# Layer 3 of a graph network: 104 message columns made on the chip from gathered node rows, in place of 52 from picked ones

## The diff under test

Layer 3 now makes 104 columns, eight to a batch in 13 batches, none to two in a chunk from the tenth chunk on. Their node rows are no longer picked by one-hot products: a copy of X is stored to device memory (`x3_tab`), and in the relation stage GpSimd gathers the 104 columns of node rows into the buffer XG. In the edge stage ScalarE doubles a batch's rows, TensorE turns them into PSUM (XT8), and VectorE masks them by the type modulo 32: 16 masks of 1,024 columns, with two codes in the upper and lower partitions. A product has 128 result rows, the weights of code c and those of code c + 32 side by side (W2), two products of 512 columns for a mask; on taking the sum, the half that the type doesn't belong to is set to zero (UPPER), and the turn back adds the halves by a product with two stacked identities (TWO). The masks are spread over the first 88 chunks. The edge weights EW lie in one bank and are refilled every 64 chunks.

```diff
+BATCHES3 = 13
+MASKS = RELS // 4
+MASKED_CHUNKS = 88
+LAST_MASK = [MASKED_CHUNKS * (i + 1) // BATCHES3 - 1 for i in range(BATCHES3)]
...
+        made[t] = min(left, 2 if left > 4 else 1)
...
+        def project_relations(WHI, WLO, SRC_X, XG, xg_in):
...
+                        pool.wait_ge(src_in, 16)
+                        pool.wait_ge(x_stored, 16)
+                        for j, (t, c) in enumerate(MADE_COLS):
+                            at = t * C + c
+                            pool.indirect_dma_start(
+                                out=XG[:, j, :], out_offset=None, in_=x3_tab,
+                                in_offset=bass.IndirectOffsetOnAxis(ap=SRC_X[:, at:at + 1], axis=0),
+                            ).then_inc(xg_in, 16)
...
+                        sp.dma_start(x3_tab.rearrange("(p k) f -> p k f", k=K), X[:, :, :]).then_inc(x_stored, 16)
+                        sp.dma_start(SRC_X[:, :], src).then_inc(src_in, 16)
...
+        def edges_3(WHI, WLO, XG, xg_in):
...
-                            e.gather(pool, t, C - picks3(t), REL, e.scanned)
+                            e.gather(pool, t, C - MADE_IN[t], REL, e.scanned)
...
-                            for k in FIFTHS[q]:
-                                for piece in range(3):
-                                    ins = nc.tensor.matmul(PICK[i % 2][:, :],
-                                                           XP[N, k, piece, :, :].rearrange("p a f -> p (a f)"),
-                                                           HOT[i % 2][N, k, :], start=(k == 0 and piece == 0),
-                                                           stop=(k == K - 1 and piece == 2))
...
-                                nc.tensor.matmul(MADE[0:64, :], W2[:, r, :], XM[r % 4], start=(r == 0),
-                                                 stop=(r == RELS // 2 - 1)).then_inc(used, 1)
+                        def turn(i):
+                            wait(pe, doubled, i + 1)
+                            wait(pe, masked, MASKS * i)
+                            for q in range(8):
+                                ins = nc.tensor.transpose(XT8[:, q * P:(q + 1) * P],
+                                                          X2[:, q, :, :].rearrange("p a f -> p (a f)"), IDENT[:, :])
+                            ins.then_inc(x_turned, 1)
+
+                        def multiply(i, c):
+                            wait(pe, masked, MASKS * i + c + 1)
+                            for h in range(2):
+                                ins = nc.tensor.matmul(MADE[:, h * 512:(h + 1) * 512],
+                                                       W2[:, c, :, :].rearrange("p b f -> p (b f)"),
+                                                       XM[c % 4][:, h * 512:(h + 1) * 512], start=(c == 0),
+                                                       stop=(c == MASKS - 1))
+                            ins.then_inc(used, 1)
...
+                            for q in range(8):
+                                ins = nc.tensor.matmul(BACK[:, q * 64:(q + 1) * 64], TURNED[:, q * P:(q + 1) * P],
+                                                       TWO[:, :], start=True, stop=True)
...
+                        for i in range(BATCHES3):
+                            for c in range(MASKS):
+                                if c == 12 and i + 1 < BATCHES3:
+                                    turn(i + 1)
+                                multiply(i, c)
+                                if c == 2 and i >= 1:
+                                    turn_back(i - 1)
...
+                        wait(act, xg_in, 16 * 8 * BATCHES3)
+                        double(0)
+                        double(1)
...
-                                for k in FIFTHS[q]:
-                                    ins = nc.vector.tensor_scalar(HOT[i % 2][N, k, :], ID16[i % 2][N, :],
-                                                                  NODE_F[N, k:k + 1], None, ALU.is_equal)
...
+                        def mask(j):
+                            i, c = divmod(j, MASKS)
+                            wait(v, coded, i + 1)
+                            wait(v, x_turned, i + 1)
+                            wait(v, used, j - 3)
+                            nc.vector.scalar_tensor_tensor(out=XM[c % 4][:, :], in0=CODE[i % 2][:, :],
+                                                           scalar=CODE_OF_F[:, c:c + 1], in1=XT8[:, :],
+                                                           op0=ALU.is_equal, op1=ALU.mult).then_inc(masked, 1)
+
+                        def take(i):
+                            wait(v, used, MASKS * (i + 1))
+                            wait(v, turned_back, i)
+                            nc.vector.scalar_tensor_tensor(out=TURNED[:, :], in0=UPPER[i % 2][:, :],
+                                                           scalar=CODE_OF_F[:, 0:1], in1=MADE[:, :],
+                                                           op0=ALU.is_equal, op1=ALU.mult).then_inc(taken, 1)
...
+                            for i in range(BATCHES3):
+                                if t == LAST_MASK[i] + 1:
+                                    take(i)
+                                    if i + 2 < BATCHES3:
+                                        read_types(i + 2)
+                            for j in range(MASKS_AT[t], MASKS_AT[t + 1]):
+                                mask(j)
```

More of the change, by code:

```diff
@@ L54, with masks_before, columns_made @@
 assert len(PICKED) == 8 * BATCHES
[L57 to L69, removed]
+BATCHES3 = 13
+MASKS = RELS // 4
+MASKED_CHUNKS = 88
+LAST_MASK = [MASKED_CHUNKS * (i + 1) // BATCHES3 - 1 for i in range(BATCHES3)]
+def masks_before(t):
+    i = sum(last < t for last in LAST_MASK)
+    if i == BATCHES3:
+        return MASKS * BATCHES3
+    begin = LAST_MASK[i - 1] + 1 if i else 0
+    return MASKS * i + MASKS * (t - begin) // (LAST_MASK[i] + 1 - begin)
+MASKS_AT = [masks_before(t) for t in range(NCH + 1)]
+def columns_made():
+    made, left = [0] * NCH, 0
+    for t in range(NCH):
+        left += 8 * LAST_MASK.count(t - 4)
+        made[t] = min(left, 2 if left > 4 else 1)
+        left -= made[t]
+    return made
+MADE_IN = columns_made()
+MADE_COLS = [(t, c) for t in range(NCH) for c in range(C - MADE_IN[t], C)]
+MADE_AT = [sum(MADE_IN[:t]) for t in range(NCH + 1)]
+ROWS3_AT = [sum(C - MADE_IN[q] for q in range(t % 4, t + 1, 4)) for t in range(NCH)]
+assert len(MADE_COLS) == 8 * BATCHES3
 assert NP * K == NODES and NCH % 2 == 0 and EPAD >= EDGES
@@ L83, with graph_kernel @@
 V_ALL = 64 * len(V_NAMES)
-def graph_kernel(nc, x, dst_shifted, src, ea16t, ea64t, ea9t, etype, ew, src8, src4, type4, w64, we8, cfix, w1, w2, b1, b2, wout, vecs, basis,
+def graph_kernel(nc, x, dst_shifted, src, ea16t, ea64t, ea9t, etype, ew, src8, type8, w64, we8, cfix, w1, w2, b1, b2, wout, vecs, basis,
                  out):
@@ L100, in graph_kernel @@
     relidx = dram("relidx", [P, J], I32)
+    x3_tab = dram("x3_tab", [NPAD, 64])
     spread = dram("spread", [EPAD, 64])
@@ L534, in _ @@
                         sp.wait_ge(spread_zeroed, 16 * BLANKS)
-        def project_relations(WHI, WLO):
+        def project_relations(WHI, WLO, SRC_X, XG, xg_in):
             with ExitStack() as ctx:
@@ L553, in project_relations @@
                 res_done, res_copied = s("res_done"), s("res_copied")
+                src_in, x_stored = s("src_in"), s("x_stored")
                 rel_v = rel_tab.rearrange("(p k r) f -> k p (r f)", k=K, r=RELS)
@@ L1388, in _ @@
                         all_chunks(step)
-        def edges_3(WHI, WLO):
+        def edges_3(WHI, WLO, XG, xg_in):
             with ExitStack() as ctx:
@@ L1394, in edges_3 @@
                 REL, rel_in = sb("REL", [P, J], I32, ctx), e.sem("rel_in")
-                EW_IN = sb("EW_IN", [P, J], F32, ctx)
-                EW = ctx.enter_context(nc.psum_tensor(unique("EW"), [P, 1024], F32))
+                EW_IN, EW = sb("EW_IN", [P, J], F32, ctx), e.bank("EW")
                 ew_in, ew_turned = e.sem("ew_in"), e.sem("ew_turned")
-                XP = sb("XP", [P, K, 3, 2, 64], BF16, ctx)
-                W2 = sb("W2", [P, RELS // 2, 64], F32, ctx)
-                NODE, NODE_F = sb("NODE", [P, K], I32, ctx), sb("NODE_F", [P, K], F32, ctx)
@@ L1402, in edges_3 @@
[L1402 to L1415, removed]
@@ L1416, in edges_3 @@
-                numbered, x_high, x_rest, x_middle, pieces = (e.sem("numbered"), e.sem("x_high"), e.sem("x_rest"),
-                                                              e.sem("x_middle"), e.sem("pieces"))
-                narrowed, typed, compared, read = e.sem("narrowed"), e.sem("typed"), e.sem("compared"), e.sem("read")
+                W2 = sb("W2", [P, MASKS, 2, 64], F32, ctx)
+                TWO = sb("TWO", [P, 64], F32, ctx)
+                CODE_OF, CODE_OF_F = sb("CODE_OF", [P, MASKS], I32, ctx), sb("CODE_OF_F", [P, MASKS], F32, ctx)
@@ new lines, in edges_3 @@
+                TYPE8 = e.pair("TYPE8", [P, 8 * P], I32)
```

(190 more changed lines are left out.)

## The computation

```python
def _L3_gnn_ref(node_feats, src, dst, etype, norm, basis, comp, bias, res_w, res_b, gamma, beta):
    W = jnp.einsum('rb,bio->rio', comp, basis)
    msg = node_feats[src] * norm
    seg = etype.astype(jnp.int32) * N + dst
    s = jax.ops.segment_sum(msg, seg, num_segments=R * N)
    s = s.reshape(R, N, -1)
    h = jnp.einsum('rni,rio->no', s, W) + bias
    h = jax.nn.relu(h)
    res = jax.nn.relu(node_feats @ res_w.T + res_b)
    y = h + res
    mean = jnp.mean(y, axis=0)
    var = jnp.var(y, axis=0)
    return (y - mean) * jax.lax.rsqrt(var + BN_EPS) * gamma + beta
```

## Where the time went without the edit

| what | value |
|---|---|
| median of 3 runs (lowest to highest) | 5158.73 us (5152.06 to 5159.64) |
| the profiled execution, its own time / its span | 5171.9 us / 5170.1 us |
| busy in the span: TensorE, VectorE, ScalarE, GpSimd | 76%, 79%, 40%, 72% |
| bytes moved | 1071.15 MB, 207 GB/s |
| relation stage | from about 4020 us; first store of its table issued at 4031.00 us, 25 stores issued over 122.5 us |
| layer 3's edges | from about 4165 us to about 5090 us |
| granted TensorE clock, mean of the span | 0.886 |

### One profiled run, no edit

One profiled execution on the slowest core, in us unless ns is written; L12 is line 12 of the kernel. 1 busy time (PEld: TensorE's weight loads), 2 busy tenths in 40 slices (PEclk: granted clock), 3 DMA queues, 4 the chain that ended last, 5 costly groups with the idle time before them and its releaser, 6 DMA issues. The chain is left out here.

```text
span 5170.1 us, 57179 instructions
## 1 busy us (share of the span) xinstructions
PE 3944.3 (76%) x17056; PEld 2648.8 (51%) x17056; DVE 4076.2 (79%) x6121; ACT 2087.9 (40%) x3691; POOL 3701.2 (72%) x3376
## 2 busy tenths in 40 slices
PE   0777777753999999999999676888881737888851
PEld 0444444432888898888889552333331522222211
DVE  3888888874899999999999657888886547877763
ACT  0666667751344444444444324444443421222221
POOL 4777777764788888888888547777775057777774
PEclk8899999885999999999999768888885969999985
DMA  7777777764788888888888533444432732222221
GB/s 292 270 272 269 272 274 268 271 209 149 285 325 320 318 318 321 325 319 319 317 322 326 157 89 112 124 124 123 127 117 68 335 125 63 65 63 63 65 61 46
DMA packets 351812, 1071.15 MB, mean 207 GB/s; under 512 B 95670, under 2 KB 118770, under 8 KB 310388
## 3 DMA queue, kind: packets, MB, share of 16 engines
q1 hardware_dynamic: 235924, 854.56, 43.7%
q0 software_dynamic: 101568, 156.49, 12.2%
q10 hardware_dynamic: 14112, 57.81, 2.8%
HBM read 676.88 MB, written 391.75 MB: 207 GB/s over the span
## 5 line engine op out<-in xcount | busy, mean ns | idle before, releaser
L1735 PE MATMUL COLS<-CF,XF 128*128 128x256 f32 x6272 | 1485.2, 380 | 5.6 <-DVE XF L1843 5.6
L1735 PEld LDWEIGHTS COLS<-CF,XF 128*128 128x128 f32 x6272 | 1134.5, 190 | 129.2 <-DVE XF L1843 6.0
L983 ACT ACTIVATE OUT<-SC 128x576 f32<-128x576 f32 (+3 forms) x392 | 576.7, 1471 | 1146.5 <-DVE SC L918 789.0
L1702 POOL DMA_INDIRECT G<-x_tab,SRC x784 | 832.7, 1062 | 231.1 <-issue 219.3
L866 POOL DMA_INDIRECT G<-xl_tab,SRC x784 | 753.2, 961 | 240.4 <-issue 233.6
L866 POOL DMA_INDIRECT G<-rel_tab,REL x732 | 698.3, 954 | 229.1 <-issue 222.3
L866 POOL DMA_INDIRECT G<-kv_tab,SRC x640 | 678.4, 1060 | 196.6 <-issue 194.3
L1286 PE MATMUL PICK<-HOT,KV 125*128 125x512 bf16 x2700 | 629.9, 397 | 176.8 <-ACT TURNED L1318 159.2
L1286 PEld LDWEIGHTS PICK<-HOT,KV 125*128 125x128 bf16 x2700 | 272.4, 101 | 527.4 <-issue 222.1
L1104 PE MATMUL WK<-W,HT 128*128 128x256 f32 x1568 | 444.9, 410 | 0.0
L1843 DVE TENSOR_TENSOR XF<-XT,SHB 128x4096 f32<-128x4096 f32 x98 | 432.6, 4415 | 0.0
(11 more groups left out here) (298 smaller groups left out, 6690.8 us busy)
## 6 DMA issues: line engine op xcount, KB each, us to landing
SHB<-ea9t SPq DMA_DIRECT2D x196, 1024.0 KB
wkv_tab<-WKV SPq DMA_DIRECT2D x98, 1024.0 KB, 6.2
WKV<-wkv_tab SPq DMA_DIRECT2D x98, 1024.0 KB, 5.9
scan<-OUT SPq DMA_DIRECT2D x196, 288.0 KB
scan<-OUT ACTq DMA_DIRECT2D x98, 576.0 KB
rel_tab<-YS SPq DMA_DIRECT2D x25, 2048.0 KB
RAW<-spread SPq DMA_DIRECT2D x196, 256.0 KB
spread_q<-ZQ SPq DMA_DIRECT2D x98, 512.0 KB, 4.0
```

Of the source, the lines that this page charges most:

```text
L983: nc.scalar.activation(self.OUT[d][:, :, 0:WD], SC[b][:, 0:WD, 1:1 + C].rearrange("p r j -> p j r"), ACT.Copy).then_inc(self.copied_out, 1)
L1702: pool.indirect_dma_start(out=e.G[0][b][:, col, :], out_offset=None, in_=x1_tab, in_offset=bass.IndirectOffsetOnAxis(ap=SRC[:, at:at + 1], ...
L1735: nc.tensor.matmul(acc, XF[b][:, k, edges_], CF[:, k, :], start=(k == 0), stop=False)
```

## Measured

The edit saved 0.94% of the run time.

The kernel after takes 5107.02 us (median of four runs, 5103.97 to 5108.75) against 5159.18 us for the one before (four runs); the ratio is 0.9906, 95% interval 0.9894 to 0.9918.

What follows compares the result with a forecast made beforehand. The prediction took GpSimd's row gathers to bound layer 3. From 5159 us it took 64 for 52 fewer gathers and added 20 for the relation stage: 5115 us, 8 times in 10 between 5088 and 5150.

Steps and rivals of the forecast that it cites:

- this term: Layer 3: 52 fewer row gathers at 1.235 us each take 64 us off the path that sets the end.
- VectorE's 77 and TensorE's 83 us of 100: Layer 3's steady stretch: busy times beside 81 gathers in 100 us, with GpSimd taken as the bound.
- priced at 20 us: Relation stage: grows by about 20 us, 18 for node gather transfers and 2 for node table and indices.
- priced by layer 3's queue: Relation stage: each node gather's transfer takes 0.176 us of all engines, as in layer 3; 104 make 18 us.
- priced at 2: Relation stage: the node table and the indices add 2 us.
- GpSimd's issue: Relation stage: 104 node gathers cost about 128 us of otherwise idle GpSimd and should just fit in about 140 us.
- The rival: Layer 3: TensorE's lower clock doubles product time to 766 us, VectorE waits, ending near 5190 us; slower overall given 0.08.
- 383 were forecast: Layer 3: TensorE loses 256 us of picking and keeps 416 products of 512 columns, about 383 us.
- 842 us of GpSimd: Layer 3: GpSimd's time after the change; VectorE's and TensorE's work were both expected to stay under it.

## Afterwards

### Why the prediction was right, and what it left out

**The main cause.** Layer 3 issues 680 row gathers on GpSimd instead of 732, and they still go out back to back: from the first to the end of the last it takes 858.3 us instead of 924.4, 66.1 us less, or 1.27 us for each of the 52. With 52 dummy gathers put back into the new kernel and all else kept, the time rose from 5107 to 5168 us, and layer 3 to 922.5 us. The prediction had 64 us for this term, 1.235 us a gather, from 81 gathers counted in 100 us; from start to start two gathers lie 1.25 us apart.

**What it left out: the new way of making columns is what lets the 52 go.** The prediction took GpSimd for the one engine that sets layer 3's time, since GpSimd waited only 3.8 us for a buffer, and read VectorE's 77 and TensorE's 83 us of 100 as room. There was hardly any. With 52 gathers fewer in the old kernel, picking and all, the time fell by 16 us, from 5158 to 5143, and not by 66. The old masks, products, picks and compares form a loop between VectorE and TensorE: in 500 us of layer 3 VectorE waited 104.4 us for products and never for rows. Over 48 chunks in the middle of layer 3 this loop took 9.57 us for a chunk, while GpSimd issued a chunk's gathers in 9.18 us. So VectorE fell behind the gathers, from 3.9 us at chunk 20 to 27.8 us at chunk 72 of 98; the four row buffers, which are full at about 30 us, took that up, and VectorE caught up again in the last chunks. GpSimd all but never had to stop, and its gathers still set the whole, with little to spare. With 52 gathers fewer the buffers were full by chunk 48 (29.6 us behind), and GpSimd stood 58.4 us in layer 3 for the scan to free one. In the new kernel VectorE is at no chunk from 20 on more than 7.8 us behind.

What it is in the old loop that holds VectorE up is shown in part. Three quarters of its wait for products, 75.5 of the 104.4 us, fell on nine changes of batch, where TensorE first stood until ScalarE had placed the last column of the batch before (75.6 us in layer 3; after, the turning back waits 1.6 us in all). The change took away the picking, this wait and half of the masks together, and no run here separates them.

| whole time, us (layer 3's gathers, us) | picked columns, 52 made | gathered node rows, 104 made |
|---|---|---|
| 732 gathers in layer 3 | 5158 (924.4) | 5168 (922.5) |
| 680 gathers in layer 3 | 5143 (907.8) | 5107 (858.3) |

Down the left column 16.6 us of layer 3 go, across the top 1.9, and both together 66.1. The sum came out right because the change did both. That the old kernel still ran at GpSimd's pace, so that the term had its full size, hung on row buffers that only just held out: VectorE was up to 27.8 us behind, and at about 30 GpSimd has to stop. The prediction did not look at this, and in that it had luck.

**The relation stage was priced at 20 us and took 10.1.** The sign and the mechanism were right: the stage's stores fill the queues, and the transfers of 104 node gathers add to them. The 25 stores were issued over 134.3 us instead of 122.5, and without the node gathers the stage was 9.3 us shorter. What was mis-sized is how much of the transfers lengthens the stage. All queues together took 125.7 us of the 16 engines before (86.1% of 146) and 144.3 after (92.5% of 156), 18.6 us more, not far from the forecast of 20 for transfers. But the forecast added them in full, while some 20 us of the DMA engines' time in the stage were free before, and the stage grew by 10.1. Within the 18.6 us the shares differ from the forecast's: a gather's transfer was priced by layer 3's queue, 0.176 us of all engines; here it took 7.5% of 156 us for 104, 0.113 us each, 11.7 in place of 18. The other 7 us lie in the queue of the stores, which also carries the copy of X and the indices, priced at 2. From the queues of before over 4020 to 4166 us (kind: packets, MB, share of 16 engines):

```profile
q1 hardware_dynamic: 3847, 53.15, 85.9%
q8 instruction: 3, 0.05, 0.1%
q14 instruction: 3, 0.02, 0.1%
```

and of after, over 4009 to 4165 us:

```profile
q1 hardware_dynamic: 4107, 54.29, 84.8%
q0 software_dynamic: 3328, 3.41, 7.5%
q8 instruction: 4, 0.07, 0.2%
q14 instruction: 4, 0.03, 0.0%
...
XG<-x_tab,SRC_X POOLq DMA_INDIRECT x104, 5.8
```

The last line is the gathers' issues, with the median from issue to landing in us. The forecast of 5115 us lies 8 above the result: by the two traces this stage took 10 us less than forecast and layer 3's gathers 2 less, while the end of the span, for which nothing was set, took 2.4 more.

**GpSimd's issue fitted into the stage, as forecast.** The 104 node gathers were issued in 129.6 us (forecast: 128), and GpSimd was through 16.9 us before layer 3 began. They took 944 ns each, with 0.3 us between them, under DMA engines that were 99 to 100% busy; the 680 of layer 3 took 958 ns. The Trainium skill (Perfetto Trace Analysis, section "DMA Instruction — SWDGE (GPSIMD)") says that the profile ends such an instruction when its descriptors are written, not when its data have moved. This trace agrees: the gathers did not get longer where the transfers landed only after 5.8 us (median) and cost the stage 9.3.

**The rival, that TensorE falls to its lower clock and holds up VectorE, half happened and did not set the time.** TensorE's granted clock in layer 3 fell from 0.93 to 0.81 (1.00 is 2.4 GHz, 0.50 is 1.2) as its busy time fell from 83 to 67 us of 100, and a product's record rose from 607 ns to 712 in the mean, so that the products of layer 3 came to 462 us, where 383 were forecast, and 766 in the rival. VectorE waited 53.7 us for the products at its 12 changes of batch, and then made up for it: GpSimd did not wait for a buffer once. The prediction set the engines against 842 us of GpSimd and put the rival near 5190 us without showing the working of either; 680 gathers at its 1.235 us make 840, and they took 858.3.

### What to carry to other kernels

An engine that never waits need not be the only bound: look at whether the engine that consumes its work ever waits for it, and how far behind it runs. Here, over 500 us in the middle of layer 3, VectorE's wait for rows was nil before, and 111.6 us after. The first warns that taking work off GpSimd alone brings little (16 of 66 us), the second that now GpSimd alone sets the pace. And work moved into another stage is priced by what is full there: the idle issuer was free, the transfers were not, and of 18.6 us of them 10.1 lengthened the stage.

### What was not expected of the hardware

A gather of 128 rows of 256 bytes held the DMA engines for 0.113 us in the relation stage, from a table of 0.8 MB and beside full store queues, and for 0.176 us in layer 3, from a table of 52 MB, with 32 packets for each in both (3,328 for 104, 23,249 for 728). No run here tells whether the size of the table or something else makes the difference.
